# Two-layer gated cross-attention on one Trainium2 chip: feed-forward weight slabs take a place outside the slab ring and are clipped in another order

**Profile.** How to read it: one execution, slowest core, us unless ns; L and a number is a source line. 1 busy time by engine, 2 the same in 40 slices (tenths; PEclk the granted TensorE clock), 3 DMA queues, 4 the chain that set the end, 5 groups by cost and what they waited for, 6 DMA issues and landing times.

```text
span 395.0 us, 5154 instructions; the slowest of 8 cores (390.4 to 395.0 us)
## 1 busy us (share of the span) xinstructions
PE 373.5 (95%) x1864; PEld 305.6 (77%) x1864; DVE 300.4 (76%) x448; ACT 250.1 (63%) x424; POOL 56.9 (14%) x48
## 2 busy tenths in 40 slices
PE   8999799989999999999999999999958999999994
PEld 7787577867777787878788889888826978888774
DVE  2645487964956788989989996869828978799864
ACT  4542214564274989898799777823435788899930
POOL 1003103100301011010101010003981000000000
PEclk9999999998999999999999999999967999999998
DMA  7986275457411996767859494635952687655001
GB/s 197 295 297 178 90 213 213 129 192 207 166 53 49 332 302 175 262 190 237 252 179 273 145 297 122 212 118 151 318 159 80 168 256 257 194 178 217 0 2 46
DMA packets 22698, 73.09 MB, mean 185 GB/s; under 512 B 2656, under 2 KB 4128, under 8 KB 22672
## 3 DMA queue, kind: packets, MB, share of 16 engines
q1 hardware_dynamic: 22672, 72.76, 58.6%
HBM read 72.29 MB, written 0.46 MB: 184 GB/s over the span
## 4 chain that ended last, share of the span: by engine, by line
PE 57%; issue 13%; DMA 9%; POOL 8%; DVE 7%; ACT 3%; SPq 3%; POOLq 0%; ACTq 0%; DVEq 0%
PE bank L619 11%; PE bank L621 11%; PE bank L620 11%; POOL w_raw L585 5%; PE bank L797 5%; PE bank L626 4%; DMA w_raw<-wk 4%; PE bank L630 4%; PE bank L627 4%; DVE w_lo L1052 2%; PE bank L817 2%; PE bank L814 2%; PE bank L815 2%; DMA w_raw<-wv 2%; POOL k_rstd L597 2%
## 5 line engine op out<-in xcount | busy, mean ns | idle before, releaser
L951 ACT ACTIVATE w_hi<-w_raw 128x1024 fp32r<-128x1024 f32 (+3 forms) x135 | 130.4, 999 | 67.4 <-DMA w_raw<-wv 25.6
L1052 DVE TENSOR_TENSOR w_lo<-w_raw,w_hi 128x1024 fp32r<-128x1024 f32 (+3 forms) x128 | 141.1, 1134 | 14.8 <-ACT w_hi L951 10.4
L619 PE MATMUL bank<-w_hi,xT 128*112 128x512 f32 (+1 forms) x148 | 58.0, 392 | 5.0 <-DVE w_lo L1070 3.1
L619 PE MATMUL bank<-w_hi,cT 128*125 128x512 f32 (+1 forms) x144 | 55.2, 383 | 4.1 <-DVE w_lo L1052 3.4
L620 PE MATMUL bank<-w_lo,xT 128*112 128x512 f32 (+1 forms) x148 | 56.9, 385 | 0.0
L621 PE MATMUL bank<-w_hi,xT 128*112 128x512 f32 (+1 forms) x148 | 56.9, 385 | 0.0
L620 PE MATMUL bank<-w_lo,cT 128*125 128x512 f32 (+1 forms) x144 | 54.1, 375 | 0.0
L621 PE MATMUL bank<-w_hi,cT 128*125 128x512 f32 (+1 forms) x144 | 53.9, 374 | 0.0
L619 PEld LDWEIGHTS bank<-w_hi,xT 128*112 128x112 f32 x148 | 26.5, 179 | 13.0 <-DVE w_lo L1070 4.6
L1001 ACT ACTIVATE probs<-bank,nmax 112x487 f32<-112x487 f32 x48 | 31.4, 665 | 7.9 <-DVE nmax L1203 7.7
L619 PEld LDWEIGHTS bank<-w_hi,cT 128*125 128x125 f32 x144 | 26.7, 185 | 10.0 <-DVE w_lo L1052 5.2
(11 more groups left out here) (154 smaller groups left out, 628.3 us busy)
## 6 DMA issues: line engine op xcount, KB each, us to landing
w_raw<-wo SPq DMA_DIRECT2D x44, 512.0 KB, 5.7
w_raw<-wq SPq DMA_DIRECT2D x32, 512.0 KB, 5.4
w_raw<-wf SPq DMA_DIRECT2D x16, 512.0 KB, 6.7
w_raw<-wq SPq DMA_DIRECT2D x16, 384.0 KB, 5.5
w_raw<-wv SPq DMA_DIRECT2D x8, 512.0 KB, 6.2
w_raw<-wk SPq DMA_DIRECT2D x7, 512.0 KB, 11.4
w_raw<-wk SPq DMA_DIRECT2D x8, 384.0 KB, 4.5
w_raw<-wv SPq DMA_DIRECT2D x8, 384.0 KB, 3.8
```

The lines of the kernel that those rows point to most:

```text
L619: pe.matmul(out, stat[0], mov[0], start=start, stop=False)
L951: act.activation(high_of(slab)[:, begun:], raw_of(slab)[:, begun:], ACT.Copy).then_inc(w_high, 1)
L1052: return dve.tensor_tensor(out, raw, f32(high), ALU.subtract)
```

**Timings so far.**

| what | before |
|---|---|
| time, median of three (lowest to highest) | 408.8 us (395.94 to 431.29) |
| the profiled execution: its own time, span of the slowest core | 396.84 us, 395.0 us |
| spans of the eight cores | 390.4 to 395.0 us |
| TensorE busy, share of the span | 373.5 us, 95% |
| VectorE, ScalarE, GpSimd busy | 300.4 us (76%), 250.1 us (63%), 56.9 us (14%) |
| chain that ended last | TensorE 57%, issue 13%, DMA 9%, GpSimd 8% (of it 5% the clip, L585), VectorE 7% |
| last products of layer 0's attention: scores end, values end | about 240.9 us, 259.1 us |
| GpSimd's work between 235 and 270 us | 245.72 us (0.69 us) and 246.35 us (0.11 us) |
| transposed x ready for the feed-forward matmuls | about 278.9 us |

**Task.**

```python
x = x + tanh(g_xattn[0]) * L0_xattn(layernorm(x), ctx)   # 32 heads of 128, 8 kv heads, RMS norm on q and k
x = x + tanh(g_ffn[0])   * L0_ffn(layernorm(x))          # below
x = x + tanh(g_xattn[1]) * L1_xattn(layernorm(x), ctx)   # 16 heads of 96, 4 kv heads
x = x + tanh(g_ffn[1])   * L1_ffn(layernorm(x))          # router and 8 low-rank experts

def L0_ffn(x, weight):                                   # weight 1024 x 1024
    x_scale = 448 / max(|x|);  w_scale = 448 / max(|weight|)
    return clip(x * x_scale, -448, 448) @ clip(weight * w_scale, -448, 448) / (x_scale * w_scale)
```

**Patch.** The `wf` slabs no longer pass through the ring of 11 places, which now holds all other slabs. They get eight places of their own: `wf` 0 to 2 in memory that held layer 0's keys, behind layer 1's keys and their raw rows, and `wf` 3 to 7 in memory that held layer 0's values, behind layer 1's. SyncE loads the first three once the last scores of layer 0 have been made, and the other five once its last product with the values has been made. GpSimd clips `wf` 0 to 4 and VectorE 5 to 7; `WP` 0 to 3 stand before the keys of layer 1 are transposed, `WP` 4 where all five stood. The three lists of places are new (their numbers are left out here, except `CLIPS_AT`).

```diff
--- before.py
+++ after.py
@@ -42,7 +42,9 @@
 NORMED_ON_ACT = (1, 2, 3)
 PACKED = 3
 LEAN = P // 4
-CLIPPED_ON_POOL = (3, 4, 5, 6, 7)
+CLIPPED_ON_POOL = (0, 1, 2, 3, 4)
+CLIPS_FIRST = 4
+IN_KEYS = 3
 
 
 class Layer:
@@ -239,6 +241,9 @@
         attention_group(L0, g, lambda h: queries(L0, g + 1, h))
     g = L0.groups - 1
     attention_group(L0, g, lambda h: [multiply(("wk1", 0, h), "P1", "k", t, h) for t in range(2)])
+    for k in CLIPPED_ON_POOL:
+        if k < CLIPS_FIRST:
+            put("WP", k)
     for t in range(2):
         put("KT1", t)
         put("KH1", t)
@@ -250,7 +255,8 @@
     put("LN", 1)
     put("XN", 1)
     for k in CLIPPED_ON_POOL:
-        put("WP", k)
+        if k >= CLIPS_FIRST:
+            put("WP", k)
     for j in range(PAIRS):
         if j == PAIRS - 1:
             turn_x(1)
@@ -316,21 +322,21 @@
 
 
 HIGHS_AT = (
...
 )
 LOWS_AT = (
...
 )
 CLIPS_AT = (
-    369, 371, 382
+    405, 405, 414
 )
 
 
@@ -356,6 +362,8 @@
         if e[0] in SLAB_STEPS:
             step_at[e] = len(step_at) + 1
     slab_no = {slab: n for n, slab in enumerate(slabs)}
+    ring = [slab for slab in slabs if slab[0] != "wf"]
+    ring_no = {slab: i for i, slab in enumerate(ring)}
     split = [n for n, slab in enumerate(slabs) if slab[0] != "top"]
     clipped = [n for n in split if slabs[n][0] == "wf" and slabs[n][1] not in CLIPPED_ON_POOL]
     split_at = {n: i + 1 for i, n in enumerate(split)}
@@ -429,6 +437,9 @@
     w_at = here()
     w_lo = sb("w_lo", [P, RAWS, SLAB], F32R)
     w_raw = sb("w_raw", [P, RAWS, SLAB], F32, w_at)
+    in_keys, in_values = k_at + 4 * (2 * LAYERS[1].groups * KVPAD + 2 * W1), v_at + 4 * 2 * KVT * W1
+    wf_lo = [sb("wf_lo_keys", [P, IN_KEYS, SLAB], F32R, in_keys), sb("wf_lo_values", [P, KS - IN_KEYS, SLAB], F32R, in_values)]
+    wf_raw = [sb("wf_raw_keys", [P, IN_KEYS, SLAB], F32, in_keys), sb("wf_raw_values", [P, KS - IN_KEYS, SLAB], F32, in_values)]
 
     bank = [stack.enter_context(nc.psum_tensor(f"bank{i}", [P, BANK], F32)) for i in range(8)]
     SP = bank[0:4]
@@ -437,6 +448,7 @@
 
 
     loaded = [sem(f"slab_loaded{r}") for r in range(RAWS)]
+    wf_loaded = [sem(f"wf_loaded{k}") for k in range(KS)]
     c_loaded = [sem(f"ctx_loaded{k}") for k in range(KS)]
     first_loaded, first_high, first_low = sem("first_loaded"), sem("first_high"), sem("first_low")
     x_loaded, small_loaded, stored = sem("x_loaded"), sem("small_loaded"), sem("stored")
@@ -477,19 +489,29 @@
     def high_of(slab):
         return w_hi[:, (split_at[slab_no[slab]] - 1) % HIGHS, 0:columns(slab)]
 
+    def place(slab, in_ring, outside):
+
+        if slab[0] != "wf":
+            return in_ring[:, ring_no[slab] % RAWS, 0:columns(slab)]
+        k = slab[1]
+        return outside[0][:, k, :] if k < IN_KEYS else outside[1][:, k - IN_KEYS, :]
+
     def low_of(slab):
-        return w_lo[:, slab_no[slab] % RAWS, 0:columns(slab)]
+        return place(slab, w_lo, wf_lo)
 
     def raw_of(slab):
-        return w_raw[:, slab_no[slab] % RAWS, 0:columns(slab)]
+        return place(slab, w_raw, wf_raw)
 
     def wait_split(eng, slab):
 
         eng.wait_ge(w_low, split_at[slab_no[slab]])
 
     def wait_loaded(eng, slab):
-        n = slab_no[slab]
-        eng.wait_ge(loaded[n % RAWS], 16 * (n // RAWS + 1))
+        if slab[0] == "wf":
+            eng.wait_ge(wf_loaded[slab[1]], 16)
+        else:
+            n = ring_no[slab]
+            eng.wait_ge(loaded[n % RAWS], 16 * (n // RAWS + 1))
 
     def chunk_done(eng, *event):
 
@@ -536,20 +558,28 @@
             def load(n):
 
                 if n >= RAWS:
-                    was = slabs[n - RAWS]
+                    was = ring[n - RAWS]
                     if was[0] == "top":
                         sp.wait_ge(w_topped, at[last[was]])
                     else:
                         chunk_done(sp, *last[was])
-                sp.dma_start(raw_of(slabs[n]), source(slabs[n])).then_inc(loaded[n % RAWS], 16)
+                sp.dma_start(raw_of(ring[n]), source(ring[n])).then_inc(loaded[n % RAWS], 16)
+
+            def load_wf(k):
+                sp.dma_start(raw_of(("wf", k)), source(("wf", k))).then_inc(wf_loaded[k], 16)
+
+            def due(event):
+
+                done = sum(1 for e in steps[:steps.index(event)] if e[0] in SLAB_STEPS)
+                return next(n for n in range(RAWS, len(ring)) if ring[n - RAWS][0] != "top" and step_at[last[ring[n - RAWS]]] > done)
 
             def load_context(k):
                 sp.dma_start(c_raw[:, k, :], io["ctxT"][:, k, :]).then_inc(c_loaded[k], 16)
 
 
-            sp.dma_start(raw_of(slabs[0])[:, 0:BANK], source(slabs[0])[:, 0:BANK]).then_inc(first_loaded, 16)
+            sp.dma_start(raw_of(ring[0])[:, 0:BANK], source(ring[0])[:, 0:BANK]).then_inc(first_loaded, 16)
             load_context(0)
-            sp.dma_start(raw_of(slabs[0])[:, BANK:SLAB], source(slabs[0])[:, BANK:SLAB]).then_inc(loaded[0], 16)
+            sp.dma_start(raw_of(ring[0])[:, BANK:SLAB], source(ring[0])[:, BANK:SLAB]).then_inc(loaded[0], 16)
             load_context(1)
             for i in range(1, PAIRS):
                 load(i)
@@ -557,7 +587,17 @@
                 load_context(2 * i + 1)
             sp.dma_start(x_sb[:], io["x"]).then_inc(x_loaded, 16)
             sp.dma_start(small[:], io["small"]).then_inc(small_loaded, 16)
-            for n in range(PAIRS, len(slabs)):
+            last_group = LAYERS[0].groups - 1
+            keys_dead, values_dead = ("S", 0, last_group, G - 1), ("PV", 0, last_group)
+            for n in range(PAIRS, len(ring)):
+                if n == due(keys_dead):
+                    sp.wait_ge(scored, at[keys_dead])
+                    for k in range(IN_KEYS):
+                        load_wf(k)
+                if n == due(values_dead):
+                    sp.wait_ge(weighted, at[values_dead])
+                    for k in range(IN_KEYS, KS):
+                        load_wf(k)
                 load(n)
             for h in range(UPS):
                 sp.wait_ge(added, 3 * ADDS + h + 1)
```

**Forecast.** The prediction took GpSimd's clips, which TensorE waits for in the feed-forward stage, as the bound: 396.8 - 9.3 (waiting) + 1.5 (VectorE) - 1 (freed ring) = 388.0 us, range 382 to 397 us.

**Outcome.** New time over old: 0.966, so faster.

The kernel after takes 383.62 us (median of four runs, 383.39 to 385.25). Its ratio to the kernel before is 0.966, 95% interval 0.959 to 0.974. Before has by now four times (395.94, 398.89, 408.8 and 431.29 us, median 403.85 us), and the ratio leaves out the two long ones, which belong to a slower state in which some cores show a lower clock. Its profiled execution took 396.84 us, that of after 383.43 us.

The account below looks back on a forecast made before the run.

Parts of the forecast that it names:

- GpSimd's clip sets the pace: Feed-forward stage: GpSimd's five clips, started at 274.37 us and taking 20.34 us, about 4.1 us a slab, hold back TensorE.
- 9.3 us of waiting go from the feed-forward matmuls: Last three feed-forward slabs: multiplied at 1.40 us each, they end at 291.8 us instead of 301.1 us, saving 9.3 us.
- The DMA engines stand nearly still when the slabs are loaded: Feed-forward slab loads: moved to a time when the DMA engines are nearly idle, share 0.01 between 265 and 270 us.
- VectorE takes back 1.5 us: Feed-forward stage: VectorE has little idle time and its three clips stand near the layer norm's chain, costing 1.5 us.
- The freed ring brings 1 us in layer 1: Layer 1's loads: the ring, freed of eight slabs, lets them start earlier, worth perhaps 1 us.
- new places only as a danger: Slower case: early loads delay attention's slabs and new places make VectorE late for softmax and norms; about 401 us.

**Why the prediction was right, and what it missed.**

- **"GpSimd's clip sets the pace": right.** This is the main cause of the measured gain. In the kernel before GpSimd clipped the last five feed-forward slabs behind the layer norm, 20.3 us in a row, and TensorE waited for each of the last three. With only the order and sharing of the clips changed (and the split places that go with them), and the slabs still in the ring, the stage from the first residual add of the attention to the last of the feed-forward shortened from 33.3 to 27.3 us and the kernel took 390.3 us (ratio 0.983). With all five clips of the kernel after put back behind the norm the stage grew from 25.3 to 36.2 us and the kernel took 395.5 us; 4.9 of these 10.9 us arise ahead of the first feed-forward matmul, because ScalarE's splits of the first three slabs still stood ahead of its copies of x. With the memory outside the ring alone, and the old order, the kernel took 396.3 us (ratio 0.999).
- **"9.3 us of waiting go from the feed-forward matmuls": right in kind, and read on the core where it was largest.** On the slowest cores these matmuls went from 20.7 to 12.7 us, 8.1 us, where the forecast had 9.3 - 1.5 = 7.8 us; in the mean of the cores it is 6.8 us (19.5 to 12.7), as only the slowest core of before had a stage of 34.6 us, and the others 32.4 to 33.4 us. The whole stage shortened by 9.4 us on the slowest cores and by 8.0 us in the mean. The runs split the 8.0 us: 6.0 us for the order, 1.2 us for loads that no longer wait for a ring place, 0.8 us for the fourth clip ahead of the norm. The loads do one more thing: with the ring the stage took 26.0 to 30.5 us depending on the core, outside it the same on all cores within 0.1 us, and the slowest core is the metric.
- **"The DMA engines stand nearly still when the slabs are loaded": not so.** The share of 0.01 is that of 265 to 270 us. The new loads are issued from 236.7 us and from 254.8 us on, and around these times the share was 0.52 (236 to 242 us) and 0.80 (254 to 260 us) in the kernel before. No harm is seen from it: the attention ended 4.2 us earlier, not later.
- **"VectorE takes back 1.5 us": right in size, but another effect of the same engine made up for it.** The third and fourth slab's matmuls wait for VectorE's low parts and come 1.4 us late, and VectorE is busy without a gap from 275 to 285 us. But a clip and a split (0.74 and 1.22 us) that stood in front of its work on x moved behind it, that work begins 3.2 us after the first residual add and not 4.9 us, and the first feed-forward matmul comes 1.4 us earlier on the slowest cores, 1.2 us in the mean. The forecast feared for the norm's chain, and the chain became shorter.
- **"The freed ring brings 1 us in layer 1": wrong.** From the end of the stage to the end of the kernel it takes 94.3 us before and 94.2 us after.
- **The step that failed is what the sum left out: the new places of the splits in layer 0.** The text named new places only as a danger. They brought 3.9 us in the profile of the kernel that has them alone, and 2.6 us in the mean span of all its undisturbed runs (394.0 us, ratio 0.9935, interval 0.989 to 0.998), and the change as a whole was 4.2 us ahead at the end of layer 0's attention. Three splits out of 135 explain most of it: ScalarE stood from 38.3 to 42.4 us in front of a value slab that was still being loaded, while a square of key values, which ran at 36.2 us once it stood ahead of the splits, waited behind it in the same in-order list; TensorE idled 2.0 to 2.7 us. With the splits of those three slabs alone moved, on ScalarE and VectorE, the mean span fell by 3.2 us (ratio 0.9905). The wait for loads of value slabs was in the page before, as ScalarE's largest idle time (25.6 us); the prediction did not ask what stood behind it.

So the forecast of 388.0 us was 4.4 us above the measured 383.6 us. On the slowest cores of the two profiles layer 0 gave 4.5 us that the sum did not count, the stage 9.4 us where the sum had 7.8 us, and what follows it lost 0.4 us where the sum had won 1 us; that the last two misses nearly cancel is luck. That the parts add up is only roughly shown: places alone and order alone give 0.65% and 1.7%, the remaining 1% of the 3.4% is the memory in company of the new order and the fourth early clip, of which the run with three early clips shows a part; the three parts were not all tried in pairs.

**What to carry to other kernels.**

Work that needs nothing from a barrier-like step (here a norm) should stand ahead of it in the queue of the engine that does it, and its data must be allowed to arrive there: the order gives most of the gain, the memory makes it whole and equal on all cores, and memory alone gives next to nothing. For every wait for a load on an in-order engine ask which ready instruction stands behind it; one such place cost about 3 us here. Between two kernels, compare events that both have, core by core, before crediting the whole difference to the stage one looked at.

**What the hardware showed that was not expected.**

GpSimd's clips (operations on SBUF, the on-chip memory) and VectorE's work on x stretch each other when they overlap, but not each time. With a clip of 3.70 us under way, the same 112x512 scaling took 488 or 1562 ns, and the operation behind it 428 or 1219 ns; clips took 3.70 us or up to 6.14 us. The Trainium skill, "SBUF — State Buffer", section "Who interferes with whom", says that GpSimd and a VectorE instruction in a two-port mode, which a scaling can enter, share a port pair, and that the one that comes first holds it for its whole duration while the other is blocked. The trace agrees in part: the scaling of 1.56 us in the kernel after ended at 270.34 us, 0.28 us behind the clip that ended at 270.06 us. It does not agree for the two scalings at 267.91 and 268.43 us, which lie inside the same clip (266.36 to 270.06 us) and were not slowed; the measurement decides, with the reserve that spans of GpSimd are rough.

The scatter between cores was also larger than expected. Where TensorE waited for GpSimd's clips the length of the stage differed by 2.3 us between the cores in the kernel before, 4.4 us with the new order in the ring, 2.4 us with all clips behind the norm and 2.8 us with only three splits of layer 0 moved, but by no more than 0.6 us with all places of layer 0 new and 0.9 us with the memory alone. Where the clips were done before they were asked for and the loads were early (after, and three early clips) it differed by less than 0.1 us. These are single executions.
